# A Mamba and MoE block: the Silu burst, the order of the MoE's matmuls, and a division of work between VectorE and GpSimd

## The chip, the cores and the metric

One core of a Trainium2 chip runs the whole program. The metric is device time in microseconds: the median of three runs of the kernel before is 213.66 us (213.33 to 213.99).

## The reference

`x` has 4 batches of 256 rows by 256 features, `ctx` has 256 rows by 128 features for each. What is computed is, cut to what matters:

```python
# state space model over ctx, gated by the normalised x
z = layernorm(x)
u = silu(conv4(in_proj_w @ ctx) + conv_b)
dt_lo, Bm, Cm = split(x_proj_w @ u)
delta = softplus(dt_proj_w @ dt_lo + dt_proj_b)
for t: state = state * exp(delta_t * A) + (delta_t * u_t) * B_t ; y_t = sum_n(state * C_t)   # 16 states n
x = x + tanh(g_xattn) * (y + D * u) * silu(z)
# MoE of 8 experts, two per row, computed densely for all experts
n = layernorm(x)
w = softmax(n @ router_w), all but its two largest set to 0, then normalised
act_e = silu(n @ gate_e) * (n @ up_e)
x = x + tanh(g_ffn) * sum_e w_e * (act_e @ down_e)
```

## The kernel before

Features lie on the 128 partitions (two halves, `EC`), time along the free dimension, so a state tile is 128x512. The work is in four bodies, one per batch `b`, of 16 steps, one per state `n`. For state n ScalarE makes `dab = exp(a_n * delta)` (L455, `decay`), GpSimd makes `dbu = du * B_n` (L341), VectorE runs the scan over time (L627), and the product with `C_n` goes into `ch`: on VectorE (L648) if n is in `ON_DVE[b]`, with the scan written to PSUM (`hps`), otherwise on GpSimd (L351), with the scan written to `h`. TensorE turns `ch` and adds it up over the states in PSUM (`yb`, L893, `turn_state`), two states later. The rows B_n and C_n are broadcast from DRAM by SyncE's queue in blocks of 8 states (`spread`), of which three are held.

The order on every engine is written out by hand, and each engine works through its own list. The lists run ahead by fixed leads: `dbu` by 4 states, with 8 buffers, decays by 3 states, with 3 PSUM banks. `ch` has 6 buffers, `h` has 4. Within the list, the decay of state n+3 waits for the scan of state n.

From body 1 on the MoE of batch b-1 is placed between the states of batch b:

- `gate_y` (L672, VectorE) multiplies `yb` with the turned silu(z) `szt` into `yg`; `add_residual` (L368, GpSimd) adds `yg` to x; `row_stats` (L679 to L684, VectorE) gives mean and variance; `inv_std` (L372, GpSimd) the power -0.5; `row_shift` (L688, VectorE) the shift; `normalise` (L484, ScalarE) xn.
- TensorE turns xn (`turn_xn`, L940), ScalarE takes the high part (L491), VectorE the low part (`xn_low`, L693). Each product with the MoE's weights is then three matmuls (high x high, high x low, low x high), fp32r.
- `router` gives the scores (L954, L956); VectorE ranks them (`router_max`, `router_ranks`), ScalarE exponentiates (`router_exp`), and VectorE makes the weights `wt` (`router_weights`, L741).
- `gates` and `ups` (L945 to L947) are made in four quarters q (two halves of the rows by two groups of four experts), 128x512 each, six matmuls each. ScalarE takes Silu of the gates (L502), all four in one burst between two table loads (L543, L547), with `z_silu` (L465) of the next batch in it. GpSimd multiplies with the weights of the experts (`weigh`, L378), VectorE with the ups (`hidden`, L748), TensorE turns it (`turn_hidden`, L988), ScalarE copies it (`hidden_out`, L507), and `downs` (L1000) adds up the experts. `finish` (L762) adds the result to x.

All of these go through three PSUM banks, `wb`, in the order of `FFN_BANKS`: a step that fills a bank waits until the one before it in that bank is read. After body 3 the MoE of the last batch stands alone (the tail), with eight dummy products (`keep_warm`) ahead of it. The low parts of the MoE's weights (`low_weights`, L356) are made by GpSimd at states 5 to 12 of body 0, and TensorE waits for all of them before body 1.

## Time and profile before

| | us |
|---|---|
| median of three runs | 213.66 |
| the profiled execution | 212.74 |
| its span, from the first to the last instruction | 210.9 |
| TensorE busy | 170.0 |
| VectorE busy | 154.5 |
| GpSimd busy | 145.4 |
| ScalarE busy | 119.0 |

The span is 1.8 us shorter than the time of the same execution. The mean granted clock of TensorE is 0.877 of 2.4 GHz. No engine is busy for the whole span; how busy times, waits and clock lie along the bodies is in the rows further down. PE is TensorE, DVE is VectorE, ACT is ScalarE, POOL is GpSimd, SP is SyncE.

### The profile page before, as it was taken

How to read it: one execution, taken by the hardware profiler on the slowest of the kernel's cores; microseconds unless marked ns; L12 is line 12 of the kernel's file. 1: busy time of each engine (PE TensorE's matmuls, PEld its weight loads, DVE VectorE, ACT ScalarE, POOL GpSimd, SP SyncE). 2: the span in 40 equal slices, each digit the busy share in tenths (PEclk: the TensorE clock that was granted, in tenths of full speed). 3: DMA queues.
4: the chain of work that ended last, by engine and by line, in shares of the span. 5: the costliest groups of instructions: out<-in, count | busy, mean ns of one | idle time of the engine just before them, and what ended most of it. 6: DMA issues, size and time to landing. Idle time of an engine off the chain costs nothing.

```text
span 210.9 us, 2737 instructions
## 1 busy us (share of the span) xinstructions
PE 170.0 (81%) x914; PEld 143.3 (68%) x914; DVE 154.5 (73%) x246; ACT 119.0 (56%) x240; POOL 145.4 (69%) x127
## 2 busy tenths in 40 slices
PE   8779985951538289996795999778869998989994
PEld 8648954841537278875694888567758877878883
...
DMA packets 6797, 23.18 MB, mean 110 GB/s; under 512 B 1144, under 2 KB 4096, under 8 KB 4736
## 3 DMA queue, kind: packets, MB, share of 16 engines
...
## 4 chain that ended last, share of the span: by engine, by line
POOL 37%; PE 23%; DVE 16%; issue 11%; ACT 10%; DMA 2%; POOLq 0%; SPq 0%; DVEq 0%
POOL dbu L341 17%; POOL ch L351 8%; POOL raw_gs L378 6%; PE wb L1000 5%; DVE conv_h L627 4%; PE wb L854 4%; DVE hps L627 3%; POOL wlo L356 2%; DMA conv_h<-in_conv_w_t 2%; ACT dab L455 2%; POOL du L363 2%; POOL x_sb L368 2%; PE yb L1000 2%; DVE fnm L688 1%; PE yb L893 1%
## 5 line engine op out<-in xcount | busy, mean ns | idle before, releaser
L341 POOL TENSOR_TENSOR dbu<-du,b_rows 128x512 f32<-128x512 f32 x62 | 78.2, 1279 | 6.9 <-DMA b_rows<-bc_hbm 6.6
L455 ACT ACTIVATE dab<-delta,a_neg 128x255 f32<-128x255 f32 x128 | 54.9, 467 | 42.9 <-DVE conv_h L627 26.2
L627 DVE TENSOR_TENSOR_SCAN hps<-dab,dbu 128x512 f32<-128x512 f32 x38 | 46.5, 1224 | 9.3 <-ACT dab L455 5.9
L893 PE MATMUL yb<-consts_sb,ch 128*128 128x128 f32 x256 | 43.5, 312 | 10.2 <-POOL ch L351 6.2
L893 PEld LDWEIGHTS yb<-consts_sb,ch 128*128 128x128 f32 x256 | 36.4, 163 | 17.1 <-POOL ch L351 7.7
L351 POOL TENSOR_TENSOR ch<-conv_h,c_rows 128x512 f32<-128x512 f32 x24 | 30.7, 1277 | 13.8 <-DVE conv_h L627 13.7
L627 DVE TENSOR_TENSOR_SCAN conv_h<-dab,dbu 128x512 f32<-128x512 f32 x26 | 31.6, 1216 | 1.0 <-POOL dbu L341 0.6
L648 DVE TENSOR_TENSOR ch<-hps,c_rows 128x512 f32<-128x512 f32 x38 | 26.3, 692 | 1.3
L1000 PE MATMUL wb<-down_sb,raw_gs 128*128 128x256 f32 x112 | 26.4, 380 | 0.6 <-DVE raw_gs L748 0.6
L945 PE MATMUL wb<-whi,ctx_hi 128*128 128x512 f32 x56 | 25.9, 463 | 0.0
L947 PE MATMUL wb<-whi,ctx_lo 128*128 128x512 f32 x56 | 23.7, 423 | 0.0
L946 PE MATMUL wb<-wlo,ctx_hi 128*128 128x512 f32 x56 | 23.6, 422 | 0.0
L1000 PEld LDWEIGHTS wb<-down_sb,raw_gs 128*128 128x128 f32 x112 | 20.3, 190 | 3.1 <-DVE raw_gs L748 0.9
L748 DVE TENSOR_TENSOR raw_gs<-wb,raw_gs 128x512 f32<-128x512 f32 x12 | 8.2, 683 | 8.9 <-PE wb L947 8.9
L502 ACT ACTIVATE raw_gs<-wb 128x512 f32<-128x512 f32 x12 | 7.2, 600 | 12.6 <-PE wb L947 12.6
L947 PEld LDWEIGHTS wb<-whi,ctx_lo 128*128 128x128 f32 x56 | 11.5, 206 | 2.8
L945 PEld LDWEIGHTS wb<-whi,ctx_hi 128*128 128x128 f32 x56 | 11.8, 212 | 1.8
L946 PEld LDWEIGHTS wb<-wlo,ctx_hi 128*128 128x128 f32 x56 | 11.8, 211 | 1.8
L378 POOL TENSOR_TENSOR raw_gs<-raw_gs,wt 128x512 f32<-128x512 f32 x12 | 12.5, 1041 | 0.0
L356 POOL TENSOR_TENSOR wlo<-raw_gs,whi 128x512 fp32r<-128x512 f32 x8 | 10.2, 1274 | 1.1 <-ACT whi L479 1.1
L988 PE MATMUL wb<-consts_sb,raw_gs 128*128 128x128 f32 x48 | 7.3, 276 | 2.8 <-ACT raw_gs L507 2.6
L908 PE MATMUL yb<-diag_d,u 128*128 128x128 f32 x32 | 5.4, 320 | 5.0 <-DVE yg L672 5.0
...
## 6 DMA issues: line engine op xcount, KB each, us to landing
...
```

The costliest lines, as they stand in the source:

```text
L341: gp.tensor_tensor(halves(dbu[:, g % RING, :]), du[:, b % 2, :, :], row_of(b_rows, b, n), ALU.mult)\
L351: gp.tensor_tensor(ch[:, g % CHR, :, :], halves(h[:, pool_before(b, n) % HR, :]), row_of(c_rows, b, n), ALU.mult).then_inc(chp_ready, 1)
L356: gp.tensor_tensor(piece(wlo, k), piece(raw, k), piece(whi, k).bitcast(fp32), ALU.subtract)\
L378: gp.tensor_tensor(by_expert(gs, q), by_expert(gs, q), weights_of(q), ALU.mult).then_inc(gw_ready, 1)
L455: last = act.activation(dst[:, c, 1:L], delta[:, b, c, 1:L], ACT.Exp, scale=a_neg[:, c, n:n + 1])
L627: dve.tensor_tensor_scan(dst, dab[g % DA][:, :], dbu[:, g % RING, :], 0.0, ALU.mult, ALU.add)\
L648: last = dve.tensor_tensor(ch[:, g % CHR, :, :], src, row, ALU.mult)
L893: return pe.matmul(yb[:, o:o + P], src[:, c, t * P:(t + 1) * P], ident, start=False, stop=stop, is_transpose=True)
L945: pe.matmul(out_ap, th, hi, start=(c == 0), stop=False)
L946: pe.matmul(out_ap, th, lo, start=False, stop=False)
L947: return pe.matmul(out_ap, tl, hi, start=False, stop=(c == EC - 1))
L1000: last = pe.matmul(dst[:, t * DI:(t + 1) * DI], hid_t[:, q, e * P:(e + 1) * P], down_sb[:, half * QE + e, :], start=(half == 0 and e == 0) ...
```

## The change

In the scan's division of work, products `ch` move from VectorE to GpSimd: from body 1 on VectorE keeps states 1, 4, 7, 10, 13, 15 (six instead of nine or eight). In exchange the residual add goes from GpSimd to VectorE, read from PSUM (`yg` is gone, `yb` holds it), and so does the multiplication with the experts' weights, fused with that of the ups, as one instruction for each expert. The shift of the layer norm and the router's low part go from VectorE to GpSimd. Rank and unnormalised weights of the router now lie in the PSUM bank of the scores.

The Silu burst begins at state 8 instead of 7, only when the third gate is complete, and the fourth gate's Silu comes behind `z_silu`. Gates stand at states 5, 6, 7 and 9, ups at 10, 10, 11 and 12, `hidden` at 11 to 14, and half of `turn_hidden` and all `downs` of a batch in the next body (for the last one behind state 15 and after the body). In body 0 `z_silu` has its own burst at state 11, Softplus is at state 7, and the row block for states 8 to 15 is loaded ahead of the MoE's weights. The first broadcast of C comes ahead of an input projection. Low weights are ordered by use, six at states 10 to 15 of body 0, two at the start of body 1, and TensorE waits for them piece by piece. Dummy products are added: 12 and 16 in body 1, and 16 instead of 8 in the tail.

```diff
     ON_DVE = [
-        [0, 1, 2, 3, 4, 6, 7, 8, 9, 10, 12, 13, 14, 15],
-        [1, 3, 5, 7, 9, 11, 13, 14, 15],
-        [1, 3, 5, 7, 9, 11, 13, 14, 15],
-        [1, 3, 5, 7, 9, 11, 13, 15],
+        [n for n in range(NS) if n not in (4, 6)],
+        [1, 4, 7, 10, 13, 15],
+        [1, 4, 7, 10, 13, 15],
+        [1, 4, 7, 10, 13, 15],
     ]
+    HIGH_AT = {4: (0,), 5: (1,), 8: (2, 3), 9: (4,), 10: (5,), 13: (6,), 14: (7,)}
+    LOW_AT = [10, 11, 12, 13, 14, 15]
...
-    FFN_BANKS = {"xnt": 0, "sc": 1, "g0": 0, "g1": 1, "g2": 2, "g3": 0, "u0": 1, "u1": 2, "u2": 0, "u3": 1,
-                 "t0": 2, "t1": 0, "t2": 2, "ob": 1, "t3": 0, "zt": 2}
+    FFN_BANKS = {"xnt": 0, "sc": 2, "g0": 0, "g1": 1, "g2": 2, "g3": 0, "u0": 1, "u1": 2, "u2": 0, "u3": 1,
+                 "t0": 2, "t1": 0, "zt": 2, "t2": 0, "ob": 1, "t3": 2}
...
             sp_.dma_start(router_sb[:, :, :], w_router).then_inc(ld_ffn, 16)
+            sp_.dma_start(place_of(b_rows, 1, 0, HALF), rows_of(0, HALF, HALF)).then_inc(b_ld[1], 16)
             sp_.dma_start(raw_gs[:, :], w_gate_up.rearrange("p c w e f -> p (c w e f)")).then_inc(ld_ffn, 16)
-            spread(1)
+            sp_.dma_start(place_of(c_rows, 1, 0, HALF), rows_of(0, NS + HALF, HALF)).then_inc(c_ld[1], 16)
...
             def inv_std(b):
                 gp.wait_ge(fchain, FCHAIN * b + FVAR)
                 gp.tensor_tensor(frs[:, :], fve[:, :], minus_half.to_broadcast([P, TC]), ALU.pow).then_inc(frs_ready, 1)
-            def weigh(b, q):
-                if q == 0:
-                    gp.wait_ge(w_ready, b + 1)
-                gp.wait_ge(w_read[bank_of(f"g{q}", b)], nth(f"g{q}", b) + 1)
-                gp.tensor_tensor(by_expert(gs, q), by_expert(gs, q), weights_of(q), ALU.mult).then_inc(gw_ready, 1)
+                gp.wait_ge(frs_ready, b + 1)
+                gp.tensor_tensor(fshift[:, :], fmv[:, :, 0], frs[:, :], ALU.mult).then_inc(fshift_ready, 1)
+                gp.wait_ge(fshift_ready, b + 1)
+                gp.tensor_tensor(fnm[:, :], warm[:, 0:TC], fshift[:, :], ALU.subtract).then_inc(fnm_ready, 1)
...
+                    if ffn and n == 3:
+                        inv_std(b - 1)
                     if not on_dve(b, n):
                         c_times_h(b, n)
...
-                    if not ffn and 5 <= n < 5 + PIECES:
-                        low_weights(n - 5)
-                    if ffn and 9 <= n < 9 + NQ:
-                        weigh(b - 1, n - 9)
+                    if not ffn and n == 9:
+                        low_router()
+                    if not ffn and n in LOW_AT:
+                        low_weights(LOW_AT.index(n))
+                    if b == 1 and n < PIECES - len(LOW_AT):
+                        low_weights(len(LOW_AT) + n)
...
-                        z_silu(0)
                         act.preload_act_table_set(EXP_SET)
...
+                    if not ffn and n == 11:
+                        act.preload_act_table_set(SILU_SET)
+                        z_silu(0)
+                        act.preload_act_table_set(EXP_SET)
...
+                    if ffn and n == 8:
+                        k = bank_of("g2", b - 1)
+                        act.wait_ge(w_full[k], nth("g2", b - 1) + 1)
                         act.preload_act_table_set(SILU_SET)
-                        for q in range(NQ):
+                        for q in range(NQ - 1):
                             gate_silu(b - 1, q)
                         z_silu(b)
+                        gate_silu(b - 1, NQ - 1)
                         act.preload_act_table_set(EXP_SET)
...
-                dve.scalar_tensor_tensor(flat(yg), yb[:, :], tg[:, 0:1], flat(szt), ALU.mult, ALU.mult)\
+                dve.scalar_tensor_tensor(yb[:, :], yb[:, :], tg[:, 0:1], flat(szt), ALU.mult, ALU.mult)\
                    .then_inc(yg_ready, 1)
+                dve.wait_ge(yg_ready, b + 1)
+                dve.tensor_tensor(flat(x_sb[:, b, :, :]), yb[:, :], flat(x_sb[:, b, :, :]), ALU.add).then_inc(x1_ready, 1)
...
+            def weighed(src, q):
+                t, half = q // HALVES, q % HALVES
+                for e in range(QE):
+                    cols_e = slice(e * F, (e + 1) * F)
+                    ex = half * QE + e
+                    last = dve.scalar_tensor_tensor(gs[:, q, cols_e], gs[:, q, cols_e], wt[:, t, ex:ex + 1],
+                                                    src[:, cols_e], ALU.mult, ALU.mult)
+                return last
...
-                    if ffn and n >= 10 and n - 10 < NQ:
-                        hidden(b - 1, n - 10)
+                    if ffn and n >= 11 and n - 11 < NQ:
+                        hidden(b - 1, n - 11)
...
+                if b == 0:
+                    pe.wait_ge(wlo_ready, 1 + PARTS_OF[(0, q % HALVES)])
...
+                    if b >= 2 and n == 0:
+                        turn_hidden(b - 2, 2)
+                        downs_of(b - 2, 0)
+                    if b >= 2 and n == 1:
+                        turn_hidden(b - 2, 3)
+                        downs_of(b - 2, 1)
+                    if b >= 2 and n == 2:
+                        downs_of(b - 2, 2)
...
+                    if b == 1 and n == 4:
+                        pe.wait_ge(w_read[2], nth("sc", 0))
+                        keep_warm(wb[2], 12)
+                    if ffn and n == 4:
+                        turn_xn(b - 1)
+                    if b == 1 and n == 4:
+                        keep_warm(wb[2], 16)
+                    if b >= 2 and n == 4:
+                        downs_of(b - 2, 3)
                     if ffn and n == 5:
                         router(b - 1)
                         gates(b - 1, 0)
+                    if ffn and n == 6:
+                        gates(b - 1, 1)
                     if ffn and n == 7:
                         gates(b - 1, 2)
+                    if ffn and n == 9:
                         gates(b - 1, 3)
+                    if ffn and n == 10:
                         ups(b - 1, 0)
                         ups(b - 1, 1)
+                    if ffn and n == 11:
                         ups(b - 1, 2)
+                    if ffn and n == 12:
                         ups(b - 1, 3)
+                    if ffn and n == 13:
                         turn_hidden(b - 1, 0)
+                    if ffn and n == 14:
                         turn_hidden(b - 1, 1)
+                        turn_z(b)
+                    if b == B - 1 and n == 15:
                         turn_hidden(b - 1, 2)
                         downs_of(b - 1, 0)
                         downs_of(b - 1, 1)
...
             spread_first("b_first", 0)
+            spread_first("c_first", NS)
             in_proj_of(1)
-            spread_first("c_first", NS)
             in_proj_of(2)
...
-            pe.wait_ge(wlo_ready, PIECES + 1)
-            pe.wait_ge(ld_down, 16)
...
-            downs_of(last_b - 1, 2)
-            downs_of(last_b - 1, 3)
-            keep_warm(dab[2], 8)
+            turn_hidden(last_b - 1, 3)
+            for q in (2, 3):
+                downs_of(last_b - 1, q)
+            keep_warm(dab[2], 16)
```

## Rows read from the trace of the kernel before

**Rows 1.** The page, part 4: chain that ended last, shares of the span by engine.
```profile
POOL 37%; PE 23%; DVE 16%; issue 11%; ACT 10%; DMA 2%; POOLq 0%; SPq 0%; DVEq 0%
```

**Rows 2.** Windows, bodies 1 to 3: length, busy by engine (count), clock, DMA share, GB/s.
```profile
56.00:99.80 43.80, 32.54 (x156) 27.09 (x156) 33.49 (x48) 22.67 (x47) 41.36 (x35) 0.72 0.26 96
99.80:140.10 40.30, 34.09 (x184) 28.63 (x184) 34.09 (x50) 24.27 (x51) 35.77 (x31) 0.92 0.23 85
140.10:178.00 37.90, 32.67 (x187) 27.57 (x188) 33.33 (x49) 22.62 (x47) 29.98 (x26) 0.95 0.02 8
```

**Rows 3.** Groups by line: busy us, mean ns of one | idle before.
```profile
L378 POOL TENSOR_TENSOR raw_gs<-raw_gs,wt 128x512 f32<-128x512 f32 x12 | 12.5, 1041 | 0.0
...
L842 DVE SCALAR_TENSOR_TENSOR x_sb<-wb,tg,x_sb 128x256 f32<-128x256 f32 x1 | 0.5, 485 | 3.6 <-PE wb L1000 3.6
```

**Rows 4.** Timeline of VectorE, bodies 0 and 1: start us, duration us, instruction [idle before].
```profile
20.63 0.69 DVE L648 TENSOR_TENSOR ch<-conv_h,wb 128x512 f32<-128x512 f32 x1 [2.19 <-PE wb L1020]
...
32.95 1.23 DVE L627 TENSOR_TENSOR_SCAN hps<-dab,dbu 128x512 f32<-128x512 f32 x1 [1.69 <-ACT dab L455]
...
68.15 0.75 DVE L679 BATCH_NORM_STATS2 fst<-x_sb 128x6 f32<-128x256 f32 x2 [4.15 <-POOL x_sb L368]
```

**Rows 5.** Timeline of VectorE: scores of body 1 read, then body 2.
```profile
77.05 0.19 DVE L703 TENSOR_REDUCE sc<-wb 128x16 f32<-128x32 f32 x1
...
109.64 0.97 DVE L688 SCALAR_TENSOR_TENSOR fnm<-fmv,frs 128x2 f32<-128x2 f32 x1
...
112.39 0.74 DVE L762 SCALAR_TENSOR_TENSOR x_sb<-wb,tg,x_sb 128x512 f32<-128x512 f32 x1
113.05 1.22 DVE L627 TENSOR_TENSOR_SCAN conv_h<-dab,dbu 128x512 f32<-128x512 f32 x1
114.18 0.67 DVE L693 TENSOR_TENSOR ctx_lo<-wb,ctx_hi 128x512 fp32r<-128x512 f32 x1
...
116.81 0.19 DVE L703 TENSOR_REDUCE sc<-wb 128x16 f32<-128x32 f32 x1
...
127.58 0.69 DVE L748 TENSOR_TENSOR raw_gs<-wb,raw_gs 128x512 f32<-128x512 f32 x1 [3.50 <-PE wb L947]
129.48 1.23 DVE L627 TENSOR_TENSOR_SCAN hps<-dab,dbu 128x512 f32<-128x512 f32 x1 [1.21 <-ACT dab L455]
...
131.35 0.68 DVE L748 TENSOR_TENSOR raw_gs<-wb,raw_gs 128x512 f32<-128x512 f32 x1
```

**Rows 6.** Timeline of ScalarE, body 2: the Silu burst and the decays behind it.
```profile
117.75 1.28 ACT L543 ACT_TABLE_LOAD   x1
...
125.68 0.60 ACT L502 ACTIVATE raw_gs<-wb 128x512 f32<-128x512 f32 x1 [0.79 <-PE wb L947]
126.17 1.09 ACT L465 ACTIVATE yg<-x_sb,znm,zrs 128x256 f32<-128x256 f32 x2
...
128.57 3.28 ACT L455 ACTIVATE dab<-delta,a_neg 128x255 f32<-128x255 f32 x8
```

**Rows 7.** Timeline of GpSimd, body 1: residual add, `dbu`, power.
```profile
66.83 1.28 POOL L368 TENSOR_TENSOR x_sb<-yg,x_sb 128x512 f32<-128x512 f32 x1
68.06 1.28 POOL L341 TENSOR_TENSOR dbu<-du,b_rows 128x512 f32<-128x512 f32 x1
69.47 0.72 POOL L372 TENSOR_TENSOR frs<-fve,consts_sb 128x2 f32<-128x2 f32 x1
```

**Rows 8.** Timeline of TensorE: scores of body 2, and the start of the tail.
```profile
114.90 0.38 PE L954 MATMUL wb<-rboth,ctx_hi 128*128 128x16 f32 x1 [2.02 <-DVE ctx_lo L693]
...
180.80 3.62 PE L1000 MATMUL wb<-down_sb,raw_gs 128*128 128x256 f32 x16
184.26 1.95 PE L1076 MATMUL dab<-warm 128*128 128x128 f32 x16
186.04 0.60 PE L1110 MATMUL dab<-consts_sb,xn 128*128 128x128 f32 x4
```

**Rows 9.** The chain in order of time, tail: start, time on it; a 512-column matmul.
```profile
188.97 0.23 PE wb L947
```

169 lines of the change are left out of this document (72 added, 97 removed).

## Prediction, made before the changed kernel ran

> **What bounds the kernel now.** I read the shares of the chain of waits first: GpSimd leads with 37%, TensorE has 23%, VectorE 16%, and 11% is plain issue, so no engine owns the end [rows 1]. Then the span by body. Each body is 16 scan states of one batch, and from body 1 on the MoE of the batch before it. Bodies 1 to 3 last 43.8, 40.3 and 37.9 us. In the first two of them GpSimd is busy 41.4 and 35.8 us and VectorE 33.5 and 34.1 [rows 2]. So in body 1 GpSimd is nearly full, and in body 2 both engines have 5 to 6 us of holes. The VectorE timeline shows where: 4.15 us before the row statistics in body 1, because the residual add is queued on GpSimd [rows 4, 7]; 3.50 us before the first `hidden` and 1.21 us for a decay [rows 5]. The last two have one cause. ScalarE loads the Silu table at 117.75 and computes no decay until 128.57, and during that it waits for gates one after another [rows 6]. In state steps VectorE pays 1.13 us for a scan whose product GpSimd takes (113.05 to 114.18) and 1.87 us for scan and product (129.48 to 131.35) [rows 5].
>
> All times below are against the profiled execution: 212.74 us, of which 210.9 are the span. The median of the runs is 213.66, 0.92 above it.
>
> **The change, engine by engine.** GpSimd per full body: 16 `dbu`, 10 instead of 7 products `ch`, one `du`, each a step of 1.23 us (66.83 to 68.06 [rows 7]); the residual add (1.23) and four weightings (4 x 1.04 [rows 3]) are gone, two tiny operations for the shift are added. 27 x 1.23 = 33.2, and 1.2 for the inverse deviation and the shift, makes 34.4, against 25 x 1.23 + 4.2 + 0.7 = 35.7 before. Bodies 0 and 1 also hold the eight low parts of the weights. VectorE per body: ten steps of 1.13 and six of 1.87 = 22.5 (before 24.7); `gate_y` with the residual 1.5, statistics 1.2, low part of xn 0.6, ranks 1.7, weights 0.9, finish 0.66. Four `hidden` become sixteen instructions of 128x128. No row has that size. The same operation takes 0.485 us for 256 elements [rows 3] and 0.74 for 512 [rows 5], 1.01 ns an element, so 0.355 for 128; back to back a start follows about 0.08 earlier (112.39 plus 0.74 is 113.13, and the next starts at 113.05 [rows 5]), so 0.275. Bounds are 0.22 and 0.355; I take 0.275, 4.4 us a body against 2.4. `fnm` took 0.97 us for two elements [rows 5], with two SBUF inputs while GpSimd ran; it moves away. The product `wt` has the same form and now reads one input from PSUM; I take 0.7 off for it, 1.6 for both. The sum is 33.5 against 34.2.
>
> The Trainium skill speaks against the sixteen pieces ("VectorE: DVE Perf Modes", section on the TRN2 errata): a fixed cost is paid once per instruction and many small tiles pay it each time, so tile at 512 elements or more. By its formula, elements plus 151 cycles at 0.96 GHz, a piece is an estimated 0.29 us and a body 4.6; the sum would be 0.6 us longer for the three bodies. No row here shows the size.
>
> **Body 0.** The first product waits 2.19 us for a broadcast that is queued behind an input projection [rows 4]; now it comes first, gain 2.15. The first Silu burst ended at 32.04, and state 6 waited for it until 32.95 [rows 4]. Without `z_silu` (1.0) and with its end set by the last projection, state 6 starts at 30.1. The burst for z moves to state 11 (1.3 + 1.0 + 1.3). ScalarE is late there: the Softplus burst ends near 40.3, decay 11 near 41.1, decay 15 near 50.2, at 0.82 us per decay (3.28 for four [rows 6]) and 0.5 per high part. Body 1 starts at 52.3 against 55.96. The row block for states 8 to 15 is asked for ahead of the 2 MB of weights; GpSimd's wait for it goes, and the weights land later but before ScalarE reads them.
>
> **Body 1, the part with most doubt.** VectorE has x1 at 57.9 and the statistics at 59.1 (before 68.15 and later [rows 4]). But GpSimd is still full: from state 6 at 31.4 to the end of product 2 of body 1 are 24 operations, 29.5 us, plus 0.3 for the router's low part, so 61.3; one more `dbu`, then the power (0.7 [rows 7]) and two tiny operations that no row shows. They are at least a hop each (0.1) and at most a power each (0.7); I take 0.25, by their size far below the 1.23 of 512 elements. xn is ready at 64.8. Here TensorE runs 12 dummy products behind state 2 (62.2) and 16 more behind the transposes. Each is two records; 16 records took 1.78 us at the full clock (184.26 to 186.04 [rows 8]), so 24 take 2.7 and 32 take 3.6, twice that at half clock. TensorE has worked since 57.9, so I take the first four of the 24 at half: the transposes start at 65.2, the scores at 69.7, and they are read at 70.7 against 77.05 in the old body 1 [rows 5]. From reading scores to the next body was 23.3 us in body 2 (116.81 to 140.1 [rows 2, 5]). For the new one I walked the queues: ranks 1.7, state 7, weights 0.9, state 8, decay 11, table 1.3, first gate, then on TensorE the fourth gate and first up, each six products of 0.23 [rows 9], then `hidden` (1.1), state 12 and 9.3 us to the end: 22.4. Body 2 starts at 93.1 against 99.8. **Gain 6.7.**
>
> **Body 2.** From its state 0: state 2 over at 4.1, x1 at 5.6, statistics at 6.9; GpSimd arrives at 7.4; shift at 8.6; xn at 10.1; low part 12.1 (VectorE idle 0.5); state 6 and finish to 13.9; ranks to 15.6; weights to 18.3; decay 11 done 20.4. The burst begins with three gates already complete, so it is 1.3 + 3 x 0.5 + 1.0 + 0.5 + 1.3 = 5.6 instead of 10.8 (117.75 to 128.57 [rows 6]). The first up is complete at 25.7, decay 12 at 26.9: the stall at `hidden` is 2.2 instead of 4.7. State 0 of body 3 comes at 36.3 instead of 40.3. **Gain 4.0.** The waits that take over are the first up and decay 12, nearly together. The downs at states 0 to 4 lie before the transposes and behind them, while VectorE does statistics: nothing, as long as they end (12.3) before the scores are asked for (12.7).
>
> **Body 3 and tail.** Up to the last `hidden` 34.5 against 34.9, gain 0.4. Behind it TensorE has two downs, two turns, a turn of hidden, two downs and 16 dummies instead of 8: 3.46 (two downs, 180.80 to 184.26 [rows 8]) + 0.87 + 0.44 + 3.46 + 3.56 = 11.8 us to the transposes of the last xn; before it was four downs, five turns of 0.44 and 1.78, 10.9 and a wait, up to 186.04. **Loss 0.7**; xn itself is ready 2 us earlier. The rest of the tail is bound by TensorE; the pieces of `hidden` end 0.4 later and still before their turns: nothing.
>
> **Clock.** TensorE fell to half clock after an idle of 2.02 us (114.90 [rows 8]); body 2 has a granted clock of 0.92 [rows 2], that is 16% or 6.4 us at 1.2 GHz. The new bodies have an idle of 1.0 us before the third gate and of 1.75 before the fourth. A fall there makes the fourth gate and first up 1.6 us late. I take one such fall among three bodies, **loss 1.6.**
>
> Sum: 6.7 + 4.0 + 0.4 - 0.7 - 1.6 = 8.8. 212.74 - 8.8 = 203.9, and 0.9 for the median: **204.8 us**.
>
> **Rivals.** (a) *The clock falls in all three bodies.* For: the idles are near the 2.02 that did it. Against: 1.75 is shorter, and bodies 2 and 3 have downs ahead. Two more falls, 3.2: 208.0; with falls twice as long 211. (b) *Small operations cost more.* At 0.355 a piece VectorE has 1.3 more a body, 3.9 in all; or the two shift operations cost 0.7 each, 0.9 later in each of three bodies and the tail, 3.6. Either gives 208.6. For: no row has either size. (c) *Slower: the gates and ups run wholly at half clock.* They are spread over eight states now with waits between. Scores, two gates and turns then take 8.5 us instead of 4.6 and reach past the weights; the third gate ends 4 late, the fourth and the ups each 1.4 later, and `hidden` 3 runs behind its up. The body becomes 44.6 instead of 36.3. Against: old bodies recovered within 3.4 to 6.6 us. It decides from slightly more than one whole body on; with two it is 204.8 + 16 = 221. (d) *The burst is hidden anyway*, and GpSimd's full queue keeps the old rate: only body 0 and the dummy matmuls count, about 212.9, no measurable change.
>
> **How the numbers follow.** Forecast with none or one or two falls (203 to 206.5) 0.48; (a) 0.17; (b) 0.18; (c) 0.10; (d) 0.07. A change below 0.3% is what this kernel's measurement can't tell from none. Faster is the forecast, (a), (b) and a share of (d): 0.86; same 0.04; slower 0.10. The range takes in no fall with dummies that cost nothing (201) and (a) or (b) in their worse form (211): 200.5 to 211.
>
> **What would show it.** Right: body 1 starts near 52.3, body 2 near 93, body 3 near 130; the burst from table to table takes under 6 us; the wait before the first `hidden` falls to about 2; a piece takes 0.36 us; the second dummy block ends after xn's low part. Wrong: body 1 no shorter than 41 us, a granted clock under 0.85 in body 2, GpSimd's shift over 1 us, or VectorE waiting for `dbu`.

## The result, and the profile after

The changed kernel takes 204.39 us (median, 203.96 to 204.41) against 213.50 (213.01 to 213.99) for the kernel before in the same session: a ratio of 0.9568, 95% interval 0.9542 to 0.9595. The prediction was 204.8, with a range of 200.5 to 211. The profiled execution took 204.4 us, its span 202.6, with a mean granted clock of 0.948 where it was 0.877.

The page of the changed kernel, the clock in 40 slices (part 2), the chain that ended last by engine (part 4, which answers to [rows 1]), and the group of the new pieces (part 5: busy us, mean ns of one | idle before):

```profile
PEclk9999999765858999999999999999999999999999
...
PE 36%; DVE 18%; ACT 14%; DMA 10%; issue 10%; POOL 8%; SPq 2%; DVEq 0%; POOLq 0%
...
L768 DVE SCALAR_TENSOR_TENSOR raw_gs<-raw_gs,wt,wb 128x128 f32<-128x128 f32 x56 | 15.5, 339 | 11.0 <-PE wb L960 11.0
```

GpSimd has gone from 37% of the chain to 8%. TensorE leads with 36%, though its busy time has hardly moved (165.2 us against 170.0). A piece takes 339 ns in the mean of 56. The clock line is the second thing to see. From the fourteenth slice on, some 66 us into the span, it stays at nine tenths or more. DMA has gone from 2% to 10%: the expert weights, asked for later than before, now land at 32 us, and ScalarE waits 0.31 us for them, where the prediction had them land before they are read:

```profile
32.07 0.22 ACT L485 ACTIVATE rboth<-router_sb 128x16 fp32r<-128x16 f32 x1 [0.31 <-DMA raw_gs<-in_w_gate_up]
```

Windows of the changed kernel, bodies 1 to 3, with the columns of [rows 2]. The first two lines have the same stations as there (state 0 of one body to state 0 of the next):

```profile
52.44:94.20 41.76, 32.20 (x207) 28.08 (x208) 35.88 (x59) 23.91 (x52) 38.15 (x34) 0.92 0.27 101
94.20:130.86 36.66, 30.81 (x186) 25.95 (x185) 33.19 (x60) 23.76 (x51) 34.59 (x31) 1.00 0.27 94
130.86:167.60 36.74, 31.78 (x187) 26.66 (x186) 33.27 (x59) 22.57 (x47) 28.24 (x25) 1.00 0.02 8
```

Body 1 is 2.0 us shorter than before and starts 3.5 earlier, body 2 is 3.6 shorter. Body 3 goes here to the end of its last product, as it did in [rows 2], and is 1.2 shorter, but up to the last `hidden` it is as long as before (34.87 us against 34.9). GpSimd has 3.2 us less to do in body 1 and 1.2 less in body 2, VectorE 2.4 more and 0.9 less; the 2.4 more hold the 4.06 us of one tiny instruction, which comes up below.

The VectorE timeline of the changed kernel, bodies 0 to 2, answers to [rows 4, 5]:

```profile
19.13 0.69 DVE L666 TENSOR_TENSOR ch<-conv_h,wb 128x512 f32<-128x512 f32 x1
...
30.16 1.22 DVE L645 TENSOR_TENSOR_SCAN conv_h<-dab,dbu 128x512 f32<-128x512 f32 x1 [0.95 <-ACT dab L463]
...
56.55 0.73 DVE L689 SCALAR_TENSOR_TENSOR yb<-yb,tg,szt 128x512 f32<-128x512 f32 x1
...
59.12 4.06 DVE L703 TENSOR_SCALAR fve<-fmv 128x2 f32<-128x2 f32 x1
63.09 1.21 DVE L645 TENSOR_TENSOR_SCAN conv_h<-dab,dbu 128x512 f32<-128x512 f32 x1
...
67.60 0.69 DVE L708 TENSOR_TENSOR ctx_lo<-wb,ctx_hi 128x512 fp32r<-128x512 f32 x1 [0.32 <-ACT ctx_hi L498]
...
71.77 0.19 DVE L713 TENSOR_REDUCE sc<-wb 128x16 f32<-128x32 f32 x1 [2.35 <-PE wb L969]
...
100.87 0.83 DVE L703 TENSOR_SCALAR fve<-fmv 128x2 f32<-128x2 f32 x1
...
108.50 0.18 DVE L713 TENSOR_REDUCE sc<-wb 128x16 f32<-128x32 f32 x1
...
120.76 1.12 DVE L768 SCALAR_TENSOR_TENSOR raw_gs<-raw_gs,wt,wb 128x128 f32<-128x128 f32 x4 [2.39 <-PE wb L960]
121.80 1.21 DVE L645 TENSOR_TENSOR_SCAN conv_h<-dab,dbu 128x512 f32<-128x512 f32 x1
```

The first product no longer waits, and the 4.15 us before the statistics are gone: x1 is there at 58.0. The wait before the first `hidden` is 2.39 instead of 3.50, and the 1.21 for a decay behind it is gone. But one line is new: the addition of eps to two variances (`fve`, 128x2) took 4.06 us in body 1 and 0.83 in body 2, where the same instruction takes 0.17 in the tail. In the kernel before it took 0.17 in every body: it began there only 0.12 to 0.13 us before GpSimd's running operation ended (108.39 against 108.52 in body 2), so a wait for that end could not be seen.

ScalarE in body 2 of the changed kernel, the Silu burst that answers to [rows 6]:

```profile
115.21 1.28 ACT L558 ACT_TABLE_LOAD   x1
...
117.95 1.10 ACT L471 ACTIVATE sz<-x_sb,znm,zrs 128x256 f32<-128x256 f32 x2
118.94 0.60 ACT L509 ACTIVATE raw_gs<-wb 128x512 f32<-128x512 f32 x1
...
120.85 3.26 ACT L463 ACTIVATE dab<-delta,a_neg 128x255 f32<-128x255 f32 x8
```

From the first table load to the first decay are 5.64 us (115.21 to 120.85) where [rows 6] have 10.82, and ScalarE has no idle time in between.

GpSimd in bodies 0 and 1 of the changed kernel, the latter against [rows 7], then ScalarE beside it:

```profile
32.11 1.27 POOL L360 TENSOR_TENSOR ch<-conv_h,c_rows 128x512 f32<-128x512 f32 x1
...
61.87 1.28 POOL L350 TENSOR_TENSOR dbu<-du,b_rows 128x512 f32<-128x512 f32 x1
63.25 0.71 POOL L382 TENSOR_TENSOR frs<-fve,consts_sb 128x2 f32<-128x2 f32 x1
64.04 0.20 POOL L384 TENSOR_TENSOR fshift<-fmv,frs 128x2 f32<-128x2 f32 x1
```

```profile
64.33 0.87 ACT L463 ACTIVATE dab<-delta,a_neg 128x255 f32<-128x255 f32 x2 [6.79 <-DVE conv_h L645]
65.14 1.08 ACT L491 ACTIVATE xn<-x_sb,fnm,frs 128x256 f32<-128x256 f32 x2
```

The second tiny operation of the shift starts at 64.31 and takes 0.20 as well. xn does not follow it at once: ScalarE first makes the decay of state 6, which waited for VectorE's scan of state 3 (63.09), and that scan stands behind the eps addition.

In the kernel before, GpSimd stood still in body 0 until its row block of B was there:

```profile
31.28 2.50 POOL L341 TENSOR_TENSOR dbu<-du,b_rows 128x512 f32<-128x512 f32 x2 [4.72 <-DMA b_rows<-bc_hbm]
```

The changed kernel has no such wait behind 22.11 us, and no scan waits for a `dbu` at the start of body 1, where the kernel before has waits of 0.61 and 1.21 us.

TensorE of the changed kernel: the first dummies and the transposes of body 1, the third and the fourth gate of body 2, and the dummies of the tail, against [rows 8]:

```profile
62.50 2.84 PE L1048 MATMUL wb<-warm 128*128 128x128 f32 x24
66.27 0.66 PE L953 MATMUL wb<-consts_sb,xn 128*128 128x128 f32 x4 [0.93 <-ACT xn L491]
...
112.93 0.50 PE L958 MATMUL wb<-whi,ctx_hi 128*128 128x512 f32 x1 [0.76 <-DVEq L760]
...
117.15 0.50 PE L958 MATMUL wb<-whi,ctx_hi 128*128 128x512 f32 x1 [1.70 <-ACT raw_gs L509]
...
174.12 3.73 PE L1048 MATMUL dab<-warm 128*128 128x128 f32 x32
177.69 0.60 PE L1142 MATMUL dab<-consts_sb,xn 128*128 128x128 f32 x4
```

One reading of it for later: a body is best measured from one `gate_y` (L672 before, L689 after) to the next. By that the three bodies are 42.60, 40.31 and 36.69 us before (61.40, 104.00, 144.31, 181.00), and 41.76, 36.66 and 35.46 after (56.55, 98.31, 134.97, 170.43). From the last `gate_y` to the end of the span are 29.9 before and 32.2 after. So of the 8.3 us by which the span is shorter, 4.85 are won ahead of `gate_y` of body 1, 0.84, 3.65 and 1.23 in the three bodies, and 2.27 are lost in the tail.

### The profile page after: what moved, and what is told of

Its sections match the earlier page's. It is cut to its first block, busy times and chain, and to the rows that moved or that the text cites. A ratio compares the mean times of both kernels' runs of the same rounds, so it can differ in the third digit from the quotient of the medians.

```text
span 202.6 us, 2925 instructions
## 1 busy us (share of the span) xinstructions
PE 165.2 (82%) x986; PEld 140.4 (69%) x986; DVE 153.0 (76%) x280; ACT 119.8 (59%) x242; POOL 140.8 (70%) x129
## 4 chain that ended last, share of the span: by engine, by line
PE 36%; DVE 18%; ACT 14%; DMA 10%; issue 10%; POOL 8%; SPq 2%; DVEq 0%; POOLq 0%
DMA raw_gs<-in_w_gate_up 6%; DVE conv_h L645 6%; PE wb L1019 5%; ACT dab L463 5%; PE wb L958 5%; PE wb L960 4%; PE wb L959 4%; POOL dbu L350 4%; DVE hps L645 4%; PE yb L906 4%; DMA conv_h<-in_conv_w_t 3%; POOL ch L360 3%; ACT L558 2%; DVE raw_gs L768 2%; PE wb L1048 2%
## 5 line engine op out<-in xcount | busy, mean ns | idle before, releaser
L360 POOL TENSOR_TENSOR ch<-conv_h,c_rows 128x512 f32<-128x512 f32 x32 | 41.0, 1282 | 11.7 <-DVE conv_h L645 11.7
L906 PE MATMUL yb<-consts_sb,ch 128*128 128x128 f32 x256 | 40.8, 298 | 8.0 <-DVE ch L666 6.2
L906 PEld LDWEIGHTS yb<-consts_sb,ch 128*128 128x128 f32 x256 | 33.9, 154 | 14.4 <-DVE ch L666 7.9
L645 DVE TENSOR_TENSOR_SCAN conv_h<-dab,dbu 128x512 f32<-128x512 f32 x34 | 41.0, 1214 | 2.0 <-ACT dab L463 0.9
L645 DVE TENSOR_TENSOR_SCAN hps<-dab,dbu 128x512 f32<-128x512 f32 x30 | 36.6, 1219 | 3.8 <-ACT dab L463 3.0
L768 DVE SCALAR_TENSOR_TENSOR raw_gs<-raw_gs,wt,wb 128x128 f32<-128x128 f32 x56 | 15.5, 339 | 11.0 <-PE wb L960 11.0
L666 DVE TENSOR_TENSOR ch<-hps,c_rows 128x512 f32<-128x512 f32 x30 | 20.7, 691 | 1.0
L1048 PE MATMUL wb<-warm 128*128 128x128 f32 x82 | 11.2, 301 | 1.0 <-POOL warm L326 1.0
L1048 PEld LDWEIGHTS wb<-warm 128*128 128x128 f32 x82 | 10.8, 216 | 1.0 <-POOL warm L326 1.0
L921 PEld LDWEIGHTS yb<-diag_d,u 128*128 128x128 f32 x32 | 4.7, 225 | 9.2 <-issue 9.2
```

The source lines that it names most:

```text
L360: gp.tensor_tensor(ch[:, g % CHR, :, :], halves(h[:, pool_before(b, n) % HR, :]), row_of(c_rows, b, n), ALU.mult).then_inc(chp_ready, 1)
L645: dve.tensor_tensor_scan(dst, dab[g % DA][:, :], dbu[:, g % RING, :], 0.0, ALU.mult, ALU.add)\
L666: last = dve.tensor_tensor(ch[:, g % CHR, :, :], src, row, ALU.mult)
L768: last = dve.scalar_tensor_tensor(gs[:, q, cols_e], gs[:, q, cols_e], wt[:, t, ex:ex + 1], src[:, cols_e], ALU.mult, ALU.mult)
L906: return pe.matmul(yb[:, o:o + P], src[:, c, t * P:(t + 1) * P], ident, start=False, stop=stop, is_transpose=True)
L1048: pe.matmul(dst[:, 0:P], warm[:, :], warm[:, :], start=True, stop=True)
```

## The experiments

Ratios are to the kernel before, run on the same chip; its medians were 212.9 to 213.0 in these sessions, so that the changed kernel's 0.9568 is 203.7 there. In seven profiled executions whose code is the same up to there, `gate_y` of body 1 came between 56.30 and 58.00 us, which blurs a gain below 1 us in a median. The lengths from `gate_y` to `gate_y` have less of this blur, and small effects are read from them: where the same code ran again (the run with 8 dummies in the tail) body 1 took 41.51 instead of 41.76, body 2 again 36.66 and body 3 35.45 instead of 35.46. So a difference of 0.3 us in body 1 says nothing. Each such length is from one execution.

**The burst.** The first run begins it at state 6 as soon as the scores are exponentiated, without waiting for the third gate, all gates ahead of z:

```diff
                     if ffn and n == 6:
                         router_exp(b - 1)
-                    if ffn and n == 8:
-                        k = bank_of("g2", b - 1)
-                        act.wait_ge(w_full[k], nth("g2", b - 1) + 1)
                         act.preload_act_table_set(SILU_SET)
-                        for q in range(NQ - 1):
+                        for q in range(NQ):
                             gate_silu(b - 1, q)
                         z_silu(b)
-                        gate_silu(b - 1, NQ - 1)
```

> The changed kernel with the Silu burst begun behind the router's exponential at state 6, one gate after another, z last, without the wait for the third gate; all else as in the change. Theory of the prediction: the short burst (5.6 us instead of 10.8) is what shortens the body, so each body loses part of its 3.7 us again: the decays for states 10 to 12 come late, VectorE stalls for them before state 10, some 2 us a body, 210 us. Rival: what counts is when the first Silu frees the bank for the fourth gate, and the early burst frees it sooner; then the stall at the first hidden shrinks as much as the wait for decays grows, and the time stays within 1 us of 204.4.

It took 212.93 us, a ratio of 1.0014 (0.9986 to 1.0041): the kernel is back at the time before the change, and 3 us above the 210 expected. Bodies 1 to 3 take 44.46, 39.56 and 38.37 us, 2.7, 2.9 and 2.9 more than with the change. ScalarE in its body 2:

```profile
112.03 1.28 ACT L555 ACT_TABLE_LOAD   x1
...
117.23 0.60 ACT L509 ACTIVATE raw_gs<-wb 128x512 f32<-128x512 f32 x1 [2.26 <-PE wb L956]
119.49 0.60 ACT L509 ACTIVATE raw_gs<-wb 128x512 f32<-128x512 f32 x1 [1.66 <-PE wb L956]
...
122.38 2.86 ACT L463 ACTIVATE dab<-delta,a_neg 128x255 f32<-128x255 f32 x7
```

Counted from `gate_y` the burst begins 5.8 us earlier than in the change (11.1 against 16.9) and ends 1.1 earlier (21.5 against 22.5). It lasts 10.35 us instead of 5.64, of which 3.9 are waits for the last two gates. VectorE on its side:

```profile
123.28 1.23 DVE L641 TENSOR_TENSOR_SCAN hps<-dab,dbu 128x512 f32<-128x512 f32 x1 [5.29 <-ACT dab L463]
```

It waits for decay 10, since the burst stands two states further ahead, and starts that scan 22.4 us behind `gate_y`. The change starts scan 12 at 23.5. States 10 and 11 (1.87 and 1.13) and one `hidden` (1.04) are still to come here: 26.4, or 2.9 later, which is what the body is longer. The run moves the burst and drops its wait together; what costs is that ScalarE sits in the burst while it could make two more decays. It is no exact undoing either: counted from `gate_y` the kernel before began its burst at 13.75 us, at state 7, so the run puts it earlier than it ever was. A burst at state 7 in the changed kernel was not run.

The second run leaves the burst where the change has it and only undoes the order inside it:

```diff
-                        for q in range(NQ - 1):
+                        for q in range(NQ):
                             gate_silu(b - 1, q)
                         z_silu(b)
-                        gate_silu(b - 1, NQ - 1)
```

> The change with only the order inside the burst undone: all four gates first, then silu(z). In the trace of the change the third gate's Silu ends about 118.0 and the fourth gate is complete about 118.9, so 0.9 us would be empty and z comes behind: table to decays 6.6 instead of 5.6 us in body 2. Theory of two late things (first up complete about 121.6, decay 12 about 121.8 in the change): decay 12 then decides alone, each of three bodies gets 0.6 to 1.0 us longer, 206.2 to 207.4. Rival: the first up and the queue of hidden decide and the decay has slack; then within 0.4 us of the change, 204.0 to 204.8.

It took 206.58 us (206.45 to 206.72), a ratio of 0.9690 (0.9655 to 0.9724), and its bodies 42.38, 37.50 and 36.30 us: 0.6, 0.8 and 0.8 longer, as expected. ScalarE in its body 2 (z follows at 119.70), then VectorE:

```profile
119.21 0.60 ACT L509 ACTIVATE raw_gs<-wb 128x512 f32<-128x512 f32 x1 [0.76 <-PE wb L959]
```

```profile
121.12 1.12 DVE L767 SCALAR_TENSOR_TENSOR raw_gs<-raw_gs,wt,wb 128x128 f32<-128x128 f32 x4 [2.38 <-PE wb L959]
123.00 1.22 DVE L644 TENSOR_TENSOR_SCAN conv_h<-dab,dbu 128x512 f32<-128x512 f32 x1 [0.76 <-ACT dab L463]
```

The wait for the first up is the same as with the change (2.38 against 2.39), and a wait of 0.76 for decay 12 stands behind it that the change doesn't have. So with the change first up and decay 12 are late together, as the prediction had it, and z in the gap is what brings the decay level.

**The division of work.** The next run gives the products of bodies 1 to 3 back to their old engines, and the weighting back to GpSimd, one 128x512 product a quarter, queued at states 10 to 13; all else as in the change:

```diff
     ON_DVE = [
         [n for n in range(NS) if n not in (4, 6)],
-        [1, 4, 7, 10, 13, 15],
-        [1, 4, 7, 10, 13, 15],
-        [1, 4, 7, 10, 13, 15],
+        [1, 3, 5, 7, 9, 11, 13, 14, 15],
+        [1, 3, 5, 7, 9, 11, 13, 14, 15],
+        [1, 3, 5, 7, 9, 11, 13, 15],
...
+                    if ffn and 10 <= n < 10 + NQ:
+                        weigh(b - 1, n - 10)
...
-                weighed(wb[k], q).then_inc(w_read[k], 1)
+                dve.wait_ge(gw_ready, NQ * b + q + 1)
+                dve.tensor_tensor(gs[:, q, :], wb[k][:, :], gs[:, q, :], ALU.mult).then_inc(w_read[k], 1)
```

> The changed kernel with the old division of states (VectorE takes 9, 9 and 8 products instead of 6) and the weighting back on GpSimd as one 128x512 operation; shift, residual and rank keep their new places. Theory: by the step times VectorE then has 33.7 us of work a body instead of 33.5 and GpSimd 34.9 instead of 34.4, so the division itself is worth little: 204.4 to 206, likeliest 205. Rival: the division carries the gain of body 2; then most of its 3.7 us a body come back and the time is 209 or more.

It took 207.78 us, a ratio of 0.9756 (0.9728 to 0.9784), outside what was expected (204.4 to 206, or 209 and more). The span is 3.4 us longer than the change's, and bodies 1 to 3 are 43.04, 38.96 and 35.21 us. VectorE, then GpSimd in its body 1:

```profile
90.59 0.69 DVE L785 TENSOR_TENSOR raw_gs<-wb,raw_gs 128x512 f32<-128x512 f32 x1 [2.07 <-POOL raw_gs L393]
```

```profile
89.52 1.04 POOL L393 TENSOR_TENSOR raw_gs<-raw_gs,wt 128x512 f32<-128x512 f32 x1
```

The third weighting starts without idle time ahead of it: it stands in GpSimd's list behind a `du`, a `dbu` and a product, and VectorE waits 2.07 us for it, here and again in body 2. In body 3, where no `hidden` waits for a weighting, the body is 0.25 us shorter than with the change. The expectation had counted busy time only; by these three bodies what costs is the hop through a full queue and not the division of the products, though the run moves both together and neither was run alone.

The next run keeps the weighting on VectorE but makes it two wide instructions instead of four pieces of 128 elements:

```diff
-                for e in range(QE):
-                    cols_e = slice(e * F, (e + 1) * F)
-                    ex = half * QE + e
-                    last = dve.scalar_tensor_tensor(gs[:, q, cols_e], gs[:, q, cols_e], wt[:, t, ex:ex + 1],
-                                                    src[:, cols_e], ALU.mult, ALU.mult)
-                return last
+                dve.tensor_tensor(by_expert(gs, q), by_expert(gs, q), weights_of(q), ALU.mult).then_inc(gw_ready, 1)
+                gw_count[0] += 1
+                dve.wait_ge(gw_ready, gw_count[0])
+                return dve.tensor_tensor(gs[:, q, :], src[:, :], gs[:, q, :], ALU.mult)
```

> The changed kernel with each hidden as two 128x512 operations on VectorE (weighting with two SBUF inputs, then the product with the ups) instead of four 128x128 ones. Theory: four pieces take 1.03 us a quarter, two wide steps at least 1.3, and the one with two SBUF inputs waits for GpSimd's running operation as the shift did (0.8 us more), so 1.0 us more for each of four quarters, most of it on the path behind the burst: 3 to 4 us a body, 213 to 216 us. Rival, no wait for GpSimd: 0.3 us a quarter, 207.5. Rival, the rule of the Trainium skill that 512-wide tiles win (VectorE: DVE Perf Modes, on the TRN2 errata): no slower than 204.4.

It took 214.91 us, as expected, a ratio of 1.0109 (1.0069 to 1.0150): no faster than the kernel before, and some 1% above it. VectorE in its body 1, then GpSimd beside it:

```profile
84.05 1.60 DVE L768 TENSOR_TENSOR raw_gs<-raw_gs,wt 128x512 f32<-128x512 f32 x1 [2.43 <-PE wb L961]
85.68 0.69 DVE L771 TENSOR_TENSOR raw_gs<-wb,raw_gs 128x512 f32<-128x512 f32 x1
```

```profile
83.80 1.30 POOL L361 TENSOR_TENSOR ch<-conv_h,c_rows 128x512 f32<-128x512 f32 x1
85.05 1.74 POOL L378 TENSOR_TENSOR du<-delta,u 128x512 f32<-128x512 f32 x1
```

A quarter costs 2.2 us on VectorE (84.05 to 86.29, where the next scan starts) instead of 1.04 in pieces (120.76 to 121.80 of the change). In body 1 the product with both inputs in SBUF takes 1.60, 1.30 and 1.62 us while GpSimd works and 0.67 in the one case where GpSimd stood idle as it began; and GpSimd's own operation beside it takes 1.74 instead of 1.28. In body 3 three of the four take 0.67, and that body is 1.65 us longer than with the change (37.11 us), where bodies 1 and 2 are 3.6 and 4.2 longer (45.33 and 40.82); the wait for GpSimd is the larger part, the second pass over the elements the rest. The piece has its second tensor in PSUM and suffers none of it: its mean is the 339 ns above, and four take 1.09 to 1.12 in every body, whatever GpSimd did. The advice to tile at 512 elements or more, which the prediction weighed (the Trainium skill, "VectorE: DVE Perf Modes", section on the TRN2 errata), didn't pay for this pair of forms, of which the wide one makes two passes and meets GpSimd. The Trainium skill has that on another page: a VectorE instruction with two SBUF inputs contends with a GpSimd instruction that reads SBUF, for a port pair that only one of them can hold ("SBUF — State Buffer", section "Who interferes with whom"). The trace agrees, by the 1.60 beside the 1.74.

**The eps addition.** On GpSimd, from a tensor of constants, in front of the power:

```diff
-                dve.tensor_scalar(fve[:, :], fmv[:, :, 1], EPS, None, ALU.add).then_inc(fchain, 1)
+                dve.sem_inc(fchain, 1)
...
+                gp.tensor_tensor(fve[:, :], fmv[:, :, 1], eps_sb[:, :], ALU.add).then_inc(feps_ready, 1)
+                gp.wait_ge(feps_ready, b + 2)
                 gp.tensor_tensor(frs[:, :], fve[:, :], minus_half.to_broadcast([P, TC]), ALU.pow).then_inc(frs_ready, 1)
```

> The changed kernel with the addition of epsilon moved from VectorE (128x2, SBUF to SBUF, 0.83 us in bodies 2 and 3 and 4.06 in body 1, against 0.17 in the tail) to GpSimd. Theory: VectorE's operation waits there for a gap between GpSimd's operations, so the 0.66 us go, decay 6 and normalise come 0.4 us earlier in bodies 2 and 3 and 0.6 in body 1, and the tail loses 0.1: 203.0 to 203.6 us, and state 3 of body 1 starts near 59.3 instead of 63.1. Rival: that duration is only a wait for its input that moves elsewhere, or state 3 is not on the path at all: 204.4.

It took 203.51 us, a ratio of 0.9562 (0.9529 to 0.9596), which alone is no difference from the change. The bodies are 41.05, 36.16 and 34.97 us, shorter by 0.71, 0.50 and 0.49 (0.46 in body 1 against the 41.51 of the same code). GpSimd in its body 1, then ScalarE:

```profile
64.05 0.21 POOL L385 TENSOR_TENSOR fve<-fmv,eps_sb 128x2 f32<-128x2 f32 x1
```

```profile
65.62 1.09 ACT L496 ACTIVATE xn<-x_sb,fnm,frs 128x256 f32<-128x256 f32 x2 [2.97 <-POOL fnm L391]
```

There it costs 0.21 us, and VectorE's next scan starts 0.24 us behind the statistics instead of 4.0. The decay of state 6 is then out of the way, and xn begins 0.03 us behind the shift (65.40 plus 0.19) instead of 0.63. The rest of the 4.06 us goes into VectorE's later wait for xn, which is 3.37 here and 0.32 there, so body 1 wins 0.5 to 0.7 only. Bodies 2 and 3 have no such cover and win most of the 0.66 that 0.83 lies above 0.17.

**The low parts of the weights.** Four of them go from states 14 and 15 of body 0 and 0 and 1 of body 1 to states 4 to 7 of body 1, behind GpSimd's chain for xn (the Silu burst of body 1 waits for the last, so that their source isn't overwritten):

```diff
-    LOW_AT = [10, 11, 12, 13, 14, 15]
+    LOW_AT = [10, 11, 12, 13]
...
-                    if b == 1 and n < PIECES - len(LOW_AT):
-                        low_weights(len(LOW_AT) + n)
+                    if b == 1 and 4 <= n < 4 + PIECES - len(LOW_AT):
+                        low_weights(len(LOW_AT) + n - 4)
```

> The changed kernel with the four low parts of the up weights made at states 4 to 7 of body 1 instead of before its state 2. Theory of the prediction: GpSimd's queue of 24 operations sets when body 1 gets its shift. Without four of them GpSimd is there 4.9 us earlier, but then TensorE's skip term, three turns and 24 dummy records set the transposes, 1.1 us earlier than now: 203.3 us, and GpSimd's wait of 3.3 us for state 8 is filled. Rival: GpSimd was not the limit or falls behind in states 4 to 11, then 204.4 or up to 206.

It took 203.87 us, a ratio of 0.9571 (0.9535 to 0.9607), again no difference in the median, while body 1 is 40.14 us, 1.62 shorter than with the change; bodies 2 and 3 are the same (36.62 and 35.45). Its `gate_y` of body 1 came late, at 57.95. VectorE and TensorE in its body 1:

```profile
60.52 0.80 DVE L705 TENSOR_SCALAR fve<-fmv 128x2 f32<-128x2 f32 x1
```

```profile
63.46 2.84 PE L1050 MATMUL wb<-warm 128*128 128x128 f32 x24
66.14 0.60 PE L955 MATMUL wb<-consts_sb,xn 128*128 128x128 f32 x4
```

The eps addition takes 0.80 us, as in bodies 2 and 3, since GpSimd runs one operation beside it and then a gap. And the transposes now stand directly behind the dummies: xn is no longer what they wait for.

**The dummies.** First without the 12 and the 16 of body 1:

```diff
-                    if b == 1 and n == 4:
-                        pe.wait_ge(w_read[2], nth("sc", 0))
-                        keep_warm(wb[2], 12)
...
-                    if b == 1 and n == 4:
-                        keep_warm(wb[2], 16)
```

> The changed kernel without the 12 and 16 dummy products in body 1. Theory of the prediction: the second block alone held the scores until 70.7 (in the changed kernel they are read at 71.8, 3.6 us after xn's low part is ready), and what it gives back is the clock of the first two gates. Without dummies the scores come at half clock some 1.3 us earlier, the first two gates cost 2.6 us each instead of 1.4, and the third gate ends within 1 us of where it does now: 203.5 to 205.5 us, likeliest 204.5. Rival, the dummies are pure cost: 3 us earlier, 201.5. Rival, they carry the gain: half clock through gates and ups, 208 or more.

It took 203.56 us, a ratio of 0.9565 (0.9521 to 0.9610): no difference. Body 1 is 0.76 us shorter (41.00; 0.51 against the 41.51), its granted clock 0.82 instead of 0.93 by the same stations. The matmuls of the first gate run at half clock (0.63 us apiece instead of 0.39) and still read the scores 1.2 us sooner, 13.98 instead of 15.22 us behind `gate_y`. The dummies of body 1 buy the clock and pay it back in time.

Then with half of those in the tail:

```diff
-            keep_warm(dab[2], 16)
+            keep_warm(dab[2], 8)
```

> The changed kernel with 8 dummy products ahead of the tail's transposes instead of 16. In the changed kernel the dummies end at 177.7 and xn is ready at 175.6. Theory: they are on the path, eight of them last 1.8 us, the engine works up to them without a hole, so the clock stays: 1.8 us less, 202.6. Rival: with the shorter block the clock falls before the scores, and the tail's 20 us of matmuls lose 2 to 3 us: 205 to 207.

It took 203.54 us, a ratio of 0.9549 (0.9512 to 0.9586). The tail from `gate_y` to the end is 30.38 us instead of 32.17, and the clock stays at full level; the 1.79 us are the 16 records taken away (3.73 us for 32 in the change). The medians, by their ratios, show 0.4 of it, which is no difference by their intervals, and not the 202.6 us expected. The profiled execution shows 0.6 (span 202.0 against 202.6), as its `gate_y` of body 1 came 1.45 us later.

**The start.** The kernel before, with only the first broadcast of C put ahead of an input projection:

```diff
             spread_first("b_first", 0)
-            in_proj_of(1)
             spread_first("c_first", NS)
+            in_proj_of(1)
```

> The kernel before with only the first broadcast of C moved ahead of the input projection. The prediction gave this 2.15 us at the first product. Theory: alone it is worth nothing at the end, since GpSimd still waits for its row block until 31.3 and is full from there to the shift of body 1: 213 to 213.6 us, with body 0's early states 2 us earlier. Rival: it passes through, 211.4.

It took 212.40 us (10 executions), a ratio of 0.9983 (0.9953 to 1.0013). The first product is 2.2 us earlier, `gate_y` of body 1 still 1.2 (60.18), that of body 2 1.7 and that of body 3 2.0; then body 3 takes 38.27 us instead of 36.69 at a granted clock of 0.91 instead of 0.95, and 0.4 is left at the last `gate_y`. The idle time ahead of its scores is 2.02 us in both traces, so what differs is the clock's answer to it, and a single execution can't tell whether the early start caused this. What stands is that the 2.15 us of body 0 bring no measurable gain on their own.

**Put together.** The next run has the three edits at once: eps on GpSimd, four low parts later, eight dummies in the tail.

> The change with three edits that were tried alone before: eight dummy products instead of 16 in the tail, the eps addition on GpSimd, four low parts of the up weights at states 4 to 7 of body 1 instead of states 14 and 15 of body 0 and 0 and 1 of body 1. Alone they took 1.8 us off the tail, 0.71, 0.50 and 0.49 off the three bodies, and 1.62 off body 1. If they add up: 1.8 + 0.5 + 0.5 off tail and bodies 2 and 3, and in body 1 at most the larger of 0.71 and 1.62 plus what the transposes can use, since with the low parts moved the transposes already stood directly behind the 12 dummies: 1.6 to 2.0. Sum 4.4 to 4.8 from the change's 204.4: 199.6 to 200.0, body 1 of 39.8 to 40.2 from gate_y to gate_y. Rival: the two body edits take away the same wait (GpSimd's queue before the power) and the tail is bound by its transposes of hidden; then 201.5 or more.

It took 200.70 us, a ratio of 0.9411 (0.9358 to 0.9465), and beats both kernels. Bodies 40.94, 36.18 and 34.98 us, tail 30.41: of the expected 4.4 to 4.8 (199.6 to 200.0 us), 3.5 came by the trace. Missing is the gain in body 1, 0.8 instead of 1.6 to 2.0. The transposes, directly behind the 12 dummies, start at 65.64, 8.95 us behind `gate_y`, where alone with late low parts it was 8.19; TensorE was at half clock for longer there (the turns of states 0 to 2 took 2.77 us instead of 2.23, the dummies 3.11 instead of 2.84). So the dummies had become the bound of xn's turn, and what the later low parts give body 1 depends on how long the half clock lasts, which differed between these two executions.

That calls for fewer, 4 and 8:

```diff
-                        keep_warm(wb[2], 12)
+                        keep_warm(wb[2], 4)
...
-                        keep_warm(wb[2], 16)
+                        keep_warm(wb[2], 8)
```

> As the one before, with 4 and 8 dummies in body 1 instead of 12 and 16. Theory: with xn ready earlier the dummies stand in the way (12 take 2.7 us, 16 take 3.6 us, and no idle below 1.72 us lowered the granted clock in the change's own trace), so body 1 gets 1.0 to 1.5 us shorter: 198.3 to 199.0, scores read 1 to 1.5 us earlier after gate_y. Rival: the dummies are what keeps TensorE at the full clock in body 1; then its granted clock there falls below 0.9 and the body is as long or longer than in the one before: 199.6 or more.

It took 200.87 us, a ratio of 0.9413 (0.9369 to 0.9456): the same as with 12 and 16, and not the 198.3 to 199.0 expected. Yet in the profiled execution, the fastest of the four with 199.74, body 1 is 2.6 us shorter. Windows from `gate_y` to `gate_y`, bodies 1 and 2:

```profile
56.39:94.73 38.34, 29.86 (x185) 26.34 (x186) 31.91 (x57) 23.30 (x49) 38.03 (x35) 0.93 0.30 109
94.73:132.50 37.77, 32.44 (x193) 27.21 (x191) 32.47 (x58) 24.32 (x51) 36.34 (x34) 1.00 0.18 65
```

GpSimd is busy for 38.03 of the 38.34 us of body 1. What it doesn't get done there it owes in body 2, whose transposes wait 1.82 us for xn instead of 0.23 and which takes 37.77 us instead of 36.18: of 2.6 us won, 1.6 come back. The remaining 1.0 is in this trace (span 197.9 against 199.2) but not in the medians.

The last run takes one product a body off GpSimd, that of state 9 in bodies 1 and 2, just ahead of VectorE's wait for the first up:

```diff
-        [1, 4, 7, 10, 13, 15],
-        [1, 4, 7, 10, 13, 15],
+        [1, 4, 7, 9, 10, 13, 15],
+        [1, 4, 7, 9, 10, 13, 15],
         [1, 4, 7, 10, 13, 15],
```

> As the run with 4 and 8 dummies, with the product of state 9 of bodies 1 and 2 on VectorE as well (seven products instead of six). Theory: in that run GpSimd was busy 38.03 of 38.34 us of body 1 and carried its backlog into body 2, where the first part up to the low part of xn took 8.92 us instead of 7.33 and the whole body 37.77 instead of 36.18, so 1.6 of the 2.6 us won in body 1 came back. One product less frees 1.23 us a body on GpSimd, and VectorE has 3.96 and 2.39 us of waiting behind states 8 to 11 that swallow 0.6 each. Body 1 then takes 37.1 to 38.3 from gate_y to gate_y, body 2 36.2 to 36.8, the kernel 1.0 to 2.0 us less: 198.0 to 199.5. Rival: the product is not hidden, since the fourth gate and the ups wait for the turns of ch that stand before them; then 0.6 a body longer, 200.5 or more.

It took 199.68 us (six executions, 198.10 to 200.09), a ratio of 0.9353 (0.9317 to 0.9390), just above the 198.0 to 199.5 expected. Body 2 is back at 36.20, as expected, and its wait at the first `hidden` is 1.42 us instead of 2.39, the product being hidden in it. Body 1 took 39.95 and not 37.1 to 38.3, at a clock of 0.86; these 1.6 us more also gave GpSimd time, so that the run doesn't show that body 2 owes its length to the product. TensorE in its body 1:

```profile
76.95 0.47 PE L965 MATMUL wb<-whi,ctx_hi 128*128 128x512 f32 x1 [2.33 <-ACT raw_gs L514]
...
77.94 0.63 PE L965 MATMUL wb<-whi,ctx_hi 128*128 128x512 f32 x1
```

and in that of the run before:

```profile
76.95 0.47 PE L965 MATMUL wb<-whi,ctx_hi 128*128 128x512 f32 x1 [3.23 <-ACT raw_gs L514]
...
77.72 0.39 PE L965 MATMUL wb<-whi,ctx_hi 128*128 128x512 f32 x1
```

The clock fell behind an idle of 2.33 us in one and not behind 3.23 in the other. So this version is some 4.6 us below the change (0.9353 against 0.9568, intervals apart), but against the two runs before it the intervals overlap, and that the seventh product as such wins time stays open.

## Why the prediction was right, and where it was not

**Body 0: right.** State 6 at 30.16 (predicted 30.1), body 1 at 52.44 (52.3). The run itself started 0.65 us later by its first transfers. The weights landed late enough to hold ScalarE for 0.31 us, which the prediction had at nothing.

**Body 1: 1.1 us of the gain missing.** Body 2 started at 94.20 instead of 93.1. xn was ready at 66.2 instead of 64.8, and two steps of the working failed. The first is "from state 6 at 31.4": GpSimd's operations from there to the end of product 2 took 29.8 us as worked out, but the first of them began at 32.11, so that the power began at 63.25 instead of 62.5. The second is a term put at nothing. Mean and variance were there at 59.08, as predicted, but the eps addition behind them ended 4.06 us later, and with it came late the scan of state 3, the decay of state 6 and, behind that decay in ScalarE's list, xn: 65.14, which is 0.63 us behind the shift. The power itself did not wait for the addition by more than 0.1 us, since GpSimd's queue reached it at 63.15 only. With the addition on GpSimd the 0.63 are gone, which shows this second part; the first is read from one trace. The dummies took up some 0.3 of the 1.4 us, and from there the error ran through to the transposes (66.27 against 65.2) and the scores (71.77 against 70.7). The 0.25 for each of the two tiny operations was near the 0.20 measured. That TensorE would run the first dummies at half clock was wrong too (24 records took 2.84 us, near the 2.7 of the full clock), with a small opposite sign.

**Body 2: 36.66 against 36.3.** The burst (5.64 against 5.6), the wait at `hidden` (2.39 against 2.2) and the mean piece (339 ns against 355; a step of 1.04 us a quarter against 1.1) are as worked out. The 0.36 us are within the eps addition, 0.83 instead of 0.17; with the addition on GpSimd the body is 0.50 shorter. (The holes that the prediction read as 5 to 6 us in the old body 2 are 4.5 us on GpSimd and 6.2 on VectorE; no term of its sum rests on them.)

**Body 3 and tail: 0.0 instead of 0.4, and 0.9 lost instead of 0.7.** From the start of body 3 to the last piece of `hidden` are 34.87 us (34.5 predicted), again by the eps addition. From there to the transposes are 11.96 (11.8). The run with 8 dummies shows that the 1.8 us of the added eight are pure loss.

**Clock: loss of 1.6 that did not come.** The step "I take one such fall among three bodies" failed. The idles came out as worked out, 0.76 and 1.70 for 1.0 and 1.75, and none lowered the clock: from 62.50 us, the first dummies of body 1, it stood at full level through the bodies (1.00 from 98 to 202 us).

These two terms cancel: 1.6 too pessimistic on the clock, about 2.1 too optimistic on bodies and tail (1.1, 0.4, 0.4, 0.2). For the profiled execution the sum gave 203.9 and 204.4 was measured; the 0.9 added for the median didn't come either (204.39 is the median), and so the forecast ended 0.4 above the result. Its closeness is owed in part to errors of opposite sign.

**What carries the gain.** The prediction said that the stall around the burst falls by 2.5 us a body; it fell by 2.3 in body 2 (4.71 to 2.39). The early burst shows what a burst in the wrong place costs, 2.7 to 2.9 us a body and 8.5 in all. That is more than the three bodies had won (5.7), with a burst that begins earlier than in the kernel before, and that it just equals the whole gain is chance: the 4.85 us ahead of `gate_y` of body 1 stay in that run (56.44). Of these, the earlier broadcast of C alone is worth 1.2 at that station. For the rest the traces point to the earlier row block, as GpSimd's wait of 4.72 us for it is gone and with it the scans' waits for `dbu`; no run moved the block, z's own burst or Softplus alone, so their shares stay open. What the prediction undervalued is the way of the weighting: its sum for GpSimd (34.4 against 35.7) priced busy time, not the queue between a gate and its weighting, and undoing that together with the division of products costs 3.4 us of span. These costs were each measured with the rest of the change in place and don't add up to its gain.

**Rivals.** (a) More falls: none. (b) Small operations dearer: the piece and the two shift operations weren't, but an operation that was already there became so, which no rival had; its two halves add up to 208.7 and 208.4, not both to 208.6. (c) Slower by half clock through whole bodies: bodies 2 and 3 ran at full clock, and the run without dummies, at 0.82 in body 1, wasn't slower. (d) The burst hidden anyway: body 2 is 3.65 us shorter from `gate_y` to `gate_y`, and 2.9 longer again with the early burst.
